# A f32 product with the identity against the transpose form of TensorE, in the last attention stage of an audio tower

**Profile.** How to read it: one execution, slowest core, us unless ns; L and a number is a source line. 1 busy time by engine, 2 the same in 40 slices (tenths; PEclk the granted TensorE clock), 3 DMA queues, 4 the chain that set the end, 5 groups by cost and what they waited for, 6 DMA issues and landing times.

```text
span 3176.0 us, 39964 instructions
## 1 busy us (share of the span) xinstructions
PE 2726.8 (86%) x8528; PEld 1348.6 (42%) x8528; DVE 2635.7 (83%) x3741; ACT 2053.9 (65%) x3806; POOL 2001.1 (63%) x918
## 2 busy tenths in 40 slices
PE   4788757999999999999999999999999997899785
PEld 2566522434434444434444344444444442455453
DVE  2655566999999999999999999999999997444465
ACT  2555356677777777776777777777767774555323
POOL 0000006888898888888888888888888887011121
PEclk8877678999999999999999999999999999899897
DMA  9000012333333333333333333333333332200012
GB/s 282 12 0 0 0 40 62 87 76 87 91 88 87 88 79 87 96 84 88 76 87 92 87 86 88 79 86 95 87 86 76 88 81 63 90 8 7 13 40 67
DMA packets 128815, 231.27 MB, mean 73 GB/s; under 512 B 18199, under 2 KB 118764, under 8 KB 128127
## 3 DMA queue, kind: packets, MB, share of 16 engines
q10 hardware_dynamic: 105600, 180.95, 22.7%
q1 hardware_dynamic: 20402, 45.56, 4.6%
q0 software_dynamic: 2752, 4.04, 0.4%
HBM read 201.53 MB, written 29.46 MB: 73 GB/s over the span
## 4 chain that ended last, share of the span: by engine, by line
PE 36%; DVE 29%; issue 21%; ACT 10%; DVEq 1%; DMA 1%; ACTq 1%; POOL 0%; SPq 0%; POOLq 0%
DVE arena L2088 12%; DVE ps L2074 6%; PE ps L961 6%; DVE arena L2081 6%; PE ps L917 4%; ACT arena L1462 2%; PE ps L925 2%; PE ps L933 2%; PE ps L1118 2%; PE ps L952 2%; ACT L1394 2%; PE ps L1125 1%; PE ps L1191 1%; PE ps L988 1%; PE ps L806 1%
## 5 line engine op out<-in xcount | busy, mean ns | idle before, releaser
L1742 POOL TENSOR_TENSOR arena<-arena 128x968 f32<-128x968 f32 x640 | 1582.4, 2499 | 160.3 <-DVE arena L2088 154.2
L2088 DVE TENSOR_TENSOR_SCAN arena<-arena,ps 128x484 f32<-128x484 f32 x1120 | 1234.4, 1142 | 0.0
L961 PE MATMUL ps<-arena,ident 128*128 128x484 f32 x2560 | 1137.5, 569 | 0.8 <-POOL arena L1742 0.8
L1462 ACT ACTIVATE arena<-arena,nega 128x480 f32<-128x480 f32 x1280 | 811.9, 685 | 207.2 <-DVE arena L2088 174.6
L2074 DVE TENSOR_TENSOR ps<-arena,ps 128x484 f32<-128x484 f32 x1120 | 682.1, 654 | 45.1 <-PE ps L952 41.8
L961 PEld LDWEIGHTS ps<-arena,ident 128*128 128x128 f32 x2560 | 482.6, 190 | 484.8 <-issue 465.0
L917 PE MATMUL ps<-arena,wk 128*128 128x484 f32 x640 | 290.6, 576 | 5.8 <-ACT arena L1385 5.8
L952 PE MATMUL ps<-arena,sel 128*128 128x484 bf16 x560 | 207.7, 371 | 82.2 <-DVE ps L2074 81.9
L1701 POOL PARTITION_ALL_REDUCE arena<-arena x1 | 0.4, 381 | 392.0 <-DVE arena L2008 392.0
L1766 POOL DMA_INDIRECT s_rows<-arena x32 | 34.3, 1072 | 268.6 <-DVE arena L2261 261.3
L2081 DVE TENSOR_TENSOR_SCAN arena<-arena 128x968 f32<-128x968 f32 x80 | 186.3, 2328 | 0.0
(11 more groups left out here) (333 smaller groups left out, 3852.0 us busy)
## 6 DMA issues: line engine op xcount, KB each, us to landing
arena<-bc_rows ACTq DMA_DIRECT2D x720, 242.0 KB, 3.2
s_rows<-xs SPq DMA_DIRECT2D x1, 17424.0 KB, 49.2
arena<-w_dram SPq DMA_DIRECT2D x2, 2048.0 KB, 10.2
wp<-layers_dram SPq DMA_DIRECT2D x5, 518.0 KB, 3.7
wk_rows<-arena SPq DMA_DIRECT2D x10, 256.0 KB, 2.0
wk<-wk_rows SPq DMA_DIRECT2D x5, 512.0 KB, 4.4
arena<-moe_rows_dram SPq DMA_DIRECT2D x1, 2560.0 KB, 18.1
arena<-s_rows SPq DMA_DIRECT2D x38, 66.0 KB, 1.9
```

The source lines that it names most:

```text
L961: mm = nc.tensor.matmul(bank(Y + i), ident[:], gq[:, n % DB, i, :], start=False, stop=(n == STATES - 1), skip_group_check=True)
L1462: a = nc.scalar.activation(dA[:, n % DB, i, :].rearrange("p (b t) -> p b t", b=GB)[:, :, 1:T], dt[:, par, i, :].rearrange("p (b t) -> p b ...
L1742: nc.gpsimd.tensor_tensor(gq[:, n % DB, :, :], hs[:, n % DB, :, :], cb[:, n % DB:n % DB + 1, :].to_broadcast([P, 2, N]), ALU.mult)\
L2088: nc.vector.tensor_tensor_scan(hs[:, n % DB, i, :], dA[:, n % DB, i, :], bank(DBP + i), 0.0, ALU.mult, ALU.add).then_inc(s_h.sem, 1)
```

**Starting point.**

| | us |
|---|---|
| median of 3 runs | 3179.27 |
| lowest and highest | 3178.27, 3192.37 |
| the profiled execution, its own time | 3178.27 |
| its span | 3176.0 |
| TensorE matmuls busy | 2726.8 (86%), 8528 instructions |
| VectorE busy | 2635.7 (83%), 3741 instructions |
| ScalarE busy | 2053.9 (65%), 3806 instructions |
| GpSimd busy | 2001.1 (63%), 918 instructions |

**Reference program.**

```python
def _L1_ffn_ref(x, Wq, bq, Wk, bk, Wv, bv, Wo, bo, g1, beta1, g2, beta2, Wg, bg, W1, b1, W2, b2):
    D, NH, HID, E = (128, 8, 512, 8)
    ...
    q = (x @ Wq + bq).reshape(B, S, NH, dh)
    k = (x @ Wk + bk).reshape(B, S, NH, dh)
    v = (x @ Wv + bv).reshape(B, S, NH, dh)
    scores = jnp.einsum('bqhd,bkhd->bhqk', q, k) / jnp.sqrt(jnp.float32(dh)).astype(x.dtype)
    attn = jax.nn.softmax(scores, axis=-1)
    ctx = jnp.einsum('bhqk,bkhd->bqhd', attn, v).reshape(B, S, D)
    sa = ctx @ Wo + bo
    x = _layernorm(x + sa, g1, beta1)
    t = x.reshape(-1, D)
    logits = t @ Wg + bg
    idx = jnp.argmax(logits, axis=-1)
    h = jax.nn.gelu(jnp.einsum('td,edh->teh', t, W1) + b1, approximate=False)
    y = jnp.einsum('teh,ehd->ted', h, W2) + b2
    onehot = jax.nn.one_hot(idx, E, dtype=t.dtype)
    moe = jnp.einsum('ted,te->td', y, onehot).reshape(B, S, D)
    return _layernorm(x + moe, g2, beta2)
```

**Patch.** Three loops of the last attention stage turn tiles over with TensorE: the probabilities of a unit (4 tiles of 121 x 121, 64 units), the reciprocals (4 tiles a group) and x1 (4 tiles a group). Each was a f32 matmul with the tile as the stationary operand and the identity as the moving one. Each becomes the transpose instruction with the same operands. Counts, banks, order and semaphores are the same.

```diff
@@ -1122,14 +1122,13 @@
                 if k is not None:
                     pe.wait_ge(act_.sem, act_.at(q, f"exp{k}"))
                     for i in range(UH):
-                        mm = nc.tensor.matmul(ps[0:T, (A, B_)[k % 2], T * i:T * i + T], mp_[l][:, k % 2, i, :],
-                                              ident[0:T, 0:T], start=True, stop=True)
+                        mm = nc.tensor.transpose(ps[0:T, (A, B_)[k % 2], T * i:T * i + T], mp_[l][:, k % 2, i, :],
+                                                 ident[0:T, 0:T])
                     mm.then_inc(mine.sem, 1)
                 if s == AT["rinv"]:
                     pe.wait_ge(dve_.sem, dve_.at(q, "ri"))
                     for b in range(GB):
-                        mm = nc.tensor.matmul(bank4(A)[:, b, :], rE[l][:, P * b:P * b + P], ident[0:T, 0:T],
-                                              start=True, stop=True)
+                        mm = nc.tensor.transpose(bank4(A)[:, b, :], rE[l][:, P * b:P * b + P], ident[0:T, 0:T])
                     mm.then_inc(mine.sem, 1)
                 if s == AT["sa"]:
                     pe.wait_ge(dve_.sem, dve_.at(q, "ctx"))
@@ -1147,8 +1146,7 @@
                                               x1[l][:, T * b:T * b + T], wg[:], start=True, stop=True)
                     mm.then_inc(mine.sem, 1)
                     for b in range(GB):
-                        mm = nc.tensor.matmul(ps[0:T, A, P * b:P * b + P], x1[l][:, T * b:T * b + T], ident[:],
-                                              start=True, stop=True)
+                        mm = nc.tensor.transpose(ps[0:T, A, P * b:P * b + P], x1[l][:, T * b:T * b + T], ident[:])
                     mm.then_inc(mine.sem, 1)
                 if s == AT["qkv"] + 1 and l == 1 and not later(q):
                     pe.wait_ge(t_set.sem, T_SET)
```

**Effect.** New time over old: 1.0069, so slower.

| | before | after |
|---|---|---|
| median, us (9 runs each) | 3179.27 | 3201.9 |
| lowest to highest, us | 3171.43 to 3192.97 | 3188.87 to 3210.15 |
| profiled execution, us | 3178.27 | 3208.18 |
| its span, us | 3176.0 | 3205.9 |
| mean granted clock over the span | 0.945 | 0.926 |

The changed kernel is slower: ratio 1.0069, 95% interval 1.0046 to 1.0092. A mean clock of 1.00 stands for TensorE at 2.4 GHz all the time, 0.50 for 1.2 GHz.

A forecast was written before the change was run, and what follows sets the result against it. TensorE's instruction stream was taken to bound the last attention stage; 38.4 + 5.1 + 4.2 = 47.7 us less work, of which 50 to 60% (26 us) was kept, gave 3153 us, range 3141 to 3166 us.

The forecast's parts named there:

- What bounds the stage: Last attention and routing stage, some 265 us: TensorE, busy 94.38 of 100 us at clock 1.00, sets the pace.
- the fall of the clock: In that stage, a less busy TensorE could drop to 1.2 GHz, giving about 3200 us; held unlikely, slower given 0.04.
- the expert loop: Loop already using transposes: TensorE busy 71.27 of 90 us, clock averaging 0.89, mostly 2.4 GHz; so a fall seemed unlikely.
- The price named for a fall: Half clock for 50 us of the last attention stage would lose some 45 us.
- The price of four transposes: Four records take 0.44 us, from the expert loop; saves 0.60 us a unit, 0.64 a reciprocal turn, 0.53 an x1 turn.
- the 47.7 us: TensorE work removed from the stage by 64, 8 and 8 turns: 38.4 + 5.1 + 4.2 us.
- The share that waits swallow: Waits on VectorE and ScalarE in the stage leave 50 to 60%, 26 us; swallowing nearly all would leave about 3168 us.

**Why the prediction was wrong.**

The prediction took 26 us off 3179 us, to 3153 us, and gave a slower outcome 4%. The kernel became slower, 3201.9 us. A group below is 4 of the 32 sequences; a unit is 4 tiles of 121 x 121 probabilities, 8 units a group and 64 in all.

**What bounds the stage: right.** TensorE's stream was named as the limit of the last attention stage. At a clock of 1.00 a group went from 34.3 to 31.66 us when half of each turn was taken away, so TensorE's time does reach the end of the group, in part.

**The main cause, which was put aside as unlikely: the granted clock.** The prediction named the fall of the clock as its strongest way to a slower kernel, about 3200 us, and then dismissed it on the strength of the expert loop, where transposes run, TensorE is busy 71 of 90 us and the clock averages 0.89. That step failed. With the shorter turns the clock of the stage is 0.80 to 0.82 instead of 1.00, and a group takes 37.7 us instead of 34.3. The price named for a fall was about right: 45 us there, and 6.0 us a group above the 31.66 us at full clock here, an estimated 48 us over 8 groups. What failed is that it was held unlikely. The cause lies in what the shorter turns take out of TensorE's stream, and not in the transpose form: issuing each transpose twice brought the clock back to 1.00 and the group to 34.2 us, and product turns with half their tiles, without a transpose, brought it down to 0.82 and the group to 37.7 us in four of six groups. And it is the cause, not a companion: with one unused f32 product a group added ahead of the logits the changed kernel had clock 1.00 and 31.9 to 32.0 us in five of six groups, and a ratio of 0.9953 to the kernel before instead of 1.0069.

The Trainium skill, TensorE: Matmul & The Clock Gate, Part 4 (PE-mode transpose), says that full clock "doesn't engage" for transposes, as they don't count as busy time in the same way. The doubled transposes don't agree with that here: six groups in a row at 1.00. The same page, Part 1 (The HAM clock gate), says that the throttled state is the default and that activity releases it; the run with the added product agrees (from 0.82 to 1.00 with one product more), the 14.00 us in the row below don't.

Why the expert loop misled: it is another stream, with other products between its transposes. That it mostly kept the clock with a lower busy share did not carry over to this one. The busy share is no guide in either direction: from 2735 to 2749 us the changed kernel's TensorE is busy 14.00 of 14.00 us and stays at 0.50, where the kernel before is busy 12.87 us at 1.00.

```profile
2735.00:2749.00 14.00, 14.00 (x40) 5.87 (x40) 3.97 (x6) 5.10 (x26) 0.00 (x0) 0.50 0.00 0
```

**The price of four transposes: mis-sized.** The prediction took 0.44 us from the expert loop, and so 0.60 us saved a unit. In the stage itself four transposes of a unit hold the chain for 0.61 us, and those of x1 for 0.53 us. The chain of waits of the changed kernel, at clock 1.00:

```profile
2948.24 0.61 PE ps L1125 x4
...
2956.51 0.53 PE ps L1149 x4
```

A unit saves 0.43 us, not 0.60: 64 x 0.17 = 11 us of the 47.7 us were never there. The transpose form has no part in this. With only two of the four tiles made, as products and so also in four records, the same two turns take just as long, again at clock 1.00:

```profile
2839.51 0.61 PE ps L1125 x4
...
2847.78 0.53 PE ps L1150 x4
```

From four records to eight (0.61 to 1.04 us, 0.53 to 0.97 us) each adds 0.11 us, as much as each of the four in the expert loop's 0.44 us. So the turn in the stage has a fixed part beside its records, some 0.17 us for a unit and 0.09 us for x1, that halving the records leaves in place, and the expert loop's turn has none. Why it has none isn't shown. The weight loads differ too, but they are not the reason. The view of one line gives min/median/max in ns, here for the units' loads in the changed kernel:

```profile
L1125 PEld LDWEIGHTS ps<-ident,arena x256: 180/186/329, 2721.1 to 3012.6; 121*121 121x121 f32 x128
```

and for the reciprocals' loads there:

```profile
L1131 PEld LDWEIGHTS ps<-ident,arena x32: 138/142/231, 2754.2 to 3015.1; 121*128 121x128 f32 x32
```

For a transpose a tile with 121 columns loads in 186 ns, one with 128 columns in 142 ns (141 ns in the expert loop, but 192 ns for the reciprocals' tile as a product), yet a record more costs 0.11 us with 121 columns in the stage and with 128 in the expert loop.

TensorE's busy time in a group at full clock gives the whole saving. It fell from 32.35 us to 29.03 us with only the units' turns changed and to 31.40 us with only the reciprocals' and x1's: 3.3 and 0.95 us, 34 us over 8 groups in place of the 47.7 us.

**The share that waits swallow: right in kind.** With half of each turn gone and the clock at 1.00 TensorE was busy 28.14 instead of 32.35 us a group, 4.2 us less, and the group was 2.6 us shorter, 62%; the prediction had kept 50 to 60%. Transposes give nearly the same: at a clock of 1.00 a group was 2.1 us shorter with only the units' turns changed and 0.4 us shorter with only the others. Over 8 groups that is 21 us, near the 26 us of the prediction. The gain exists. The fall of the clock takes it and 3.4 us a group beyond it.

**What stays open.** Which property of TensorE's stream decides is not settled. Less work and longer waits came together: ahead of the logits TensorE stood idle for 0.50 us in the changed kernel, with the half turns and with only the units' turns changed, and not at all in the kernel before and with the doubled transposes; the added product both filled that wait and added work. Neither is enough by itself to tell which group falls. With the added product the kernel with all three turns shortened held 1.00 in five of its six whole groups, while the one with only the units' turns shortened ran five of six at 0.95, with more TensorE work. A stretch can also go either way within one execution: in the half-turn kernel, groups of the same instructions had 0.82, 0.74, 1.00 and three times 0.82.

**What to carry to other kernels.**

In a stage that TensorE bounds and that runs at full clock, removing TensorE work is not free: read the granted clock by the period of the loop before and after, and price the case that it falls, which here cost 6 us a group against a gain of 2.6 us. A small useless product, put where TensorE waits, can be worth more than it costs (8 of them took the changed kernel from a ratio of 1.0069 to 0.9953). Take the price of a short run of instructions from rows in its own place: four records took 0.44 us in the expert loop and 0.61 us in the stage, and halving eight records there saved 0.43 us of 1.04, not half.

**What the runs showed of the hardware.**

- In the changed kernel the granted clock fell while TensorE was busy 1.00 of 1.00 us, a few microseconds after a gap of 0.50 us, and in another stretch it stayed at 0.50 through 14.00 us without any gap. A busy row full of nines says nothing of the clock.
- Transposes held the clock at 1.00 as well as products did when there were as many records as before: 201 a group, a group of 34.22 us, in both.
- A f32 product with the identity is two records per tile, a f32 transpose one; four transposes of 121 x 121 took 0.61 us where the product took 1.04 us. Record for record the two cost the same: four records 0.61 us, eight 1.04 us, in either form.
